# A small matmul job of the third layer in 64x64 tiles, its bias moved out of the matmuls

## The diff under test

`times` multiplies each tap in four matmuls of 64x64 tiles, one for each half of the slot (its image) and each half of the output partitions; the two images go to two banks of the pair. The bias matmuls are gone, with the diagonal they used. In their place `add_x3` takes `max(y, -c) + x` for `max(y + c, 0) + x`, so what it stores is too small by `c`. The means of the fourth layer's norm get `c` added before channel pairs are averaged (`less` in `group_stats`) and taken off again before they are applied (`less` in `group_factors`), and `c` is added to the last bias `PB2`. ACT's copy to `tb` reads 64 columns from each of two banks.

```diff
-        WTAP, WCB = 0, 3
+        WTAP = 0
+        NCB = 23
 ...
-                nc.scalar.activation(tb[:, s % 2, :], ps[:, 2 * pair("t", s), 0:P], ACT.Copy).then_inc(out_of("t", s)[0], 1)
+                u = pair("t", s)
+                nc.scalar.activation(tb[:, s % 2, :].rearrange("p (r c) -> p r c", r=BH), ps[:, 2 * u:2 * u + 2, 0:C], ACT.Copy
+                                     ).then_inc(out_of("t", s)[0], 1)
 ...
-            TS(WT[0:C, WCB, C:2 * C], ident[0:C, 0:C], BC[0:C, CB63:CB63 + 1], 0.5, ALU.mult, ALU.mult
-               ).then_inc(sem("taps_set"), 1)
+            TS(BC[:, NCB:NCB + 1], BC[:, CB63:CB63 + 1], -1.0, None, ALU.mult).then_inc(sem("ncb_set"), 1)
 ...
-            TT(BC[:, PB2:PB2 + 1], ps[:, 1, 0:1], BC[:, PB:PB + 1], ALU.add).then_inc(sem("bc_ready"), 1)
+            STT(out=BC[:, PB2:PB2 + 1], in0=ps[:, 1, 0:1], scalar=BC[:, PB:PB + 1], in1=BC[:, CB63:CB63 + 1],
+                op0=ALU.add, op1=ALU.add).then_inc(sem("bc_ready"), 1)
 ...
-                link(cp(to[:, 0, c], m[:, :, 0]))
+                if less is None:
+                    link(cp(to[:, 0, c], m[:, :, 0]))
+                else:
+                    link(TS(to[:, 0, c], m[:, :, 0], less, None, ALU.add))
 ...
+                if less is not None:
+                    link(TS(gmv[:, 0, c], gmv[:, 0, c], less, None, ALU.subtract))
 ...
-                group_stats(NORM3[g], st3, "bn3", me4, "stats4_ready")
+                group_stats(NORM3[g], st3, "bn3", me4, "stats4_ready", BC[:, CB63:CB63 + 1])
 ...
-                group_factors("c3", g, NORM3[g], gm4, "gnvar4")
+                group_factors("c3", g, NORM3[g], gm4, "gnvar4", BC[:, CB63:CB63 + 1])
 ...
-                STT(out=XBS[:, s, :], in0=unit(pair("y", s)), scalar=0.0, in1=XBS[:, s, :], op0=ALU.max, op1=ALU.add
+                if s == 0:
+                    dve.wait_ge(sem("ncb_set"), 1)
+                STT(out=XBS[:, s, :], in0=unit(pair("y", s)), scalar=BC[:, NCB:NCB + 1], in1=XBS[:, s, :], op0=ALU.max, op1=ALU.add
 ...
-                o = ps[:, 2 * open_pair("t", s), 0:P]
+                u = open_pair("t", s)
                 for t in range(3):
-                    for q in range(2):
-                        mm(o[C * q:C * (q + 1), :], sums[:, s % 2, t, :], WT[:, WC + t, :], t == 0, False)
-                for r in range(BH):
-                    last = mm(o[:, C * r:C * (r + 1)], ones[0:C, :], WT[0:C, WCB, C:2 * C], False, r == 1)
+                    for r, q in ((0, 0), (1, 1), (0, 1), (1, 0)):
+                        p, o = slice(C * r, C * (r + 1)), slice(C * q, C * (q + 1))
+                        last = mm(ps[o, 2 * u + r, 0:C], sums[p, s % 2, t, :], WT[p, WC + t, p], t == 0, t == 2)
                 last.then_inc(sem("t_mm"), 1)
 ...
-            pe.wait_ge(sem("taps_set"), 3 * BH + 1)
+            pe.wait_ge(sem("taps_set"), 3 * BH)
```

More of the change, by code:

```diff
@@ L969, in slot_stats, with group_stats @@
                                        ).then_inc(sem(done), 1)
-            def group_stats(slots, stats, done, to, ready):
+            def group_stats(slots, stats, done, to, ready, less=None):
                 dve.wait_ge(sem(done), 2 * slots.stop)
@@ L977, in group_stats, with group_factors @@
                 c, m = slice(slots.start, slots.stop), mv[:, slots.start % GS:(slots.stop - 1) % GS + 1, :]
-                link(cp(to[:, 0, c], m[:, :, 0]))
+                if less is None:
+                    link(cp(to[:, 0, c], m[:, :, 0]))
+                else:
+                    link(TS(to[:, 0, c], m[:, :, 0], less, None, ALU.add))
                 link(TT(to[:, 1, c], to[:, 0, c], to[:, 0, c], ALU.mult))
                 TT(to[:, 1, c], to[:, 1, c], m[:, :, 1], ALU.add).then_inc(sem(ready), 1)
-            def group_factors(job, g, slots, gmv, var):
+            def group_factors(job, g, slots, gmv, var, less=None):
                 dve.wait_ge(sem(job + "_mm"), g + 1)
```

## The computation

```python
def _L2_conv_ref(x, W, b):              # third layer
    y = conv(x, W, 3 taps along H) + b
    agent_sum = sum of y over W;  time_sum = sum of y over H
    g = (agent_sum + time_sum - y) / (H + W - 2) ** 0.5
    return relu(g + x)
x = x + _L2_conv_ref(_gn(x), ...)
x = x + _L3_conv_ref(_gn(x), ...)       # fourth layer; its last step adds a bias bp
```

## Where the time went without the edit

| | |
|---|---|
| runs | 960.47, 972.88, 967.46 us; median 967.46 |
| profiled execution | span 970.1 us from its first to its last instruction; no other time is listed for it |
| PE busy | 861.7 us, 89% |
| DVE busy | 671.1 us, 69% |
| ACT busy | 485.7 us, 50% |
| layers 2 and 3 from the first `times` to the last | 213.0 to 556.0 us |
| mean granted clock of TensorE | 0.946 of full speed |

### Its profile

One profiled execution on the slowest core, in us unless ns is written; L12 is line 12 of the kernel. 1 busy time (PEld: TensorE's weight loads), 2 busy tenths in 40 slices (PEclk: granted clock), 3 DMA queues, 4 the chain that ended last, 5 costly groups with the idle time before them and its releaser, 6 DMA issues.

```text
span 970.1 us, 23034 instructions
## 1 busy us (share of the span) xinstructions
PE 861.7 (89%) x9481; PEld 601.2 (62%) x9481; DVE 671.1 (69%) x1019; ACT 485.7 (50%) x618; POOL 198.2 (20%) x155
## 2 busy tenths in 40 slices
PE   5997567999988999899987788999999996999997
PEld 3665234445444454444445568999999993777775
DVE  4888676588769686877877642555566655777776
ACT  3675777876665655565643123222222213565554
POOL 2001000222212222222242000000000005666660
PEclk9998669999988999899999889999999997999999
DMA  9824002233333333211121111333333310111111
GB/s 191 178 38 49 6 11 82 106 130 128 108 122 129 125 107 137 91 25 25 27 48 24 24 66 47 117 130 129 103 128 130 130 66 1 47 61 54 54 63 67
DMA packets 48313, 80.08 MB, mean 83 GB/s; under 512 B 15328, under 2 KB 24672, under 8 KB 47200
## 3 DMA queue, kind: packets, MB, share of 16 engines
q1 hardware_dynamic: 43104, 69.86, 23.6%
q10 hardware_dynamic: 5120, 8.92, 3.7%
HBM read 59.90 MB, written 35.19 MB: 98 GB/s over the span
## 4 chain that ended last, share of the span: by engine, by line
PE 75%; DVE 11%; ACT 7%; issue 4%; POOL 1%; DMA 1%; ACTq 1%; SPq 0%; DVEq 0%; POOLq 0%
PE ps L1259 71%; PE ps L1641 2%; PE ps L1633 1%; ACT XB L621 1%; DVE st L968 1%; ACT WK L614 1%; PE ps L1362 1%; DVE RG L1117 1%; DVE WK L957 1%; ACT WK L627 1%; ACT WK L558 1%; DVE WK L888 1%; ACT RG L627 1%; ACT WK L581 1%; ACT WK L588 1%
## 5 line engine op out<-in xcount | busy, mean ns | idle before, releaser
L1259 PE MATMUL ps<-WK,RG 128*128 128x256 f32 (+2 forms) x1280 | 242.8, 387 | 10.2 <-DVE WK L888 5.0
L1259 PEld LDWEIGHTS ps<-WK,RG 128*128 128x128 f32 (+1 forms) x1280 | 226.7, 265 | 25.5 <-DVE WK L888 9.8
L1259 PE MATMUL ps<-WK,WT 64*64 64x512 f32 (+2 forms) x1216 | 188.2, 633 | 16.1 <-DVE WK L1033 6.8
L627 ACT ACTIVATE WK<-ps,BC 128x1024 f32<-128x1024 f32 x96 | 105.8, 1115 | 95.8 <-PE ps L1259 82.3
L1259 PE MATMUL ps<-RG,WT 64*64 64x512 f32 (+1 forms) x832 | 143.2, 650 | 8.8 <-DVE RG L1011 5.0
L739 ACT ACTIVATE WK<-ps 128x1024 f32<-128x1024 f32 x48 | 49.2, 1024 | 164.5 <-PE ps L1259 164.5
L1259 PEld LDWEIGHTS ps<-WK,WT 64*64 64x64 f32 (+1 forms) x1216 | 56.6, 145 | 114.2 <-issue 82.7
L627 ACT ACTIVATE RG<-ps,BC 128x1024 f32<-128x1024 f32 x96 | 105.9, 1116 | 23.9 <-PE ps L1259 23.8
L1259 PEld LDWEIGHTS ps<-WK 32*32 32x32 f32 (+2 forms) x4352 | 72.7, 145 | 50.7 <-issue 40.6
L1259 PE MATMUL ps<-WK 32*32 32x32 f32 (+2 forms) x4352 | 87.0, 236 | 14.1 <-issue 9.7
L536 POOL TENSOR_TENSOR RG<-WK,gates 128x512 f32 (+1 forms) x32 | 42.4, 1325 | 241.9 <-DVE WK L1206 232.9
(11 more groups left out here) (186 smaller groups left out, 1210.7 us busy)
## 6 DMA issues: line engine op xcount, KB each, us to landing
band_rows<-band_tables SPq DMA_DIRECT2D x64, 192.0 KB
band_rows<-band_tables SPq DMA_DIRECT2D x32, 384.0 KB
RG<-band_rows SPq DMA_DIRECT2D x16, 768.0 KB, 4.2
RG<-band_rows SPq DMA_DIRECT2D x8, 1536.0 KB, 6.5
WK<-WK ACTq DMA_DIRECT2D x64, 136.0 KB
XB<-in_x_dram SPq DMA_DIRECT2D x32, 256.0 KB, 12.4
out_dram<-WK SPq DMA_DIRECT2D x64, 128.0 KB, 2.1
band_tables<-sums SPq DMA_DIRECT2D x8, 94.5 KB
```

Of the source, the lines that this page charges most:

```text
L627: nc.scalar.activation(dst, unit(pair(job, s)), ACT.Silu, bias=BC[:, bias:bias + 1]).then_inc(out_of(job, s)[0], 1)
L1259: return nc.tensor.matmul(out, lhsT, rhs, start=start, stop=stop)
```

## A guess before measuring

PE was taken as the bound, with 15 of 16 `times` blocks on the chain of waits. Blocks save 19.6 us, less 0.5 for DVE and 2 for unseen waits: 17, so 967.46 becomes 950; range 942 to 961.

## Timing with the edit

Faster: a run takes 1.4% less time than it did.

The changed kernel took 955.52 us (median of 5 runs, 951.47 to 956.98), the kernel before 967.46 (960.47 to 972.88): ratio 0.9864, with 95% interval 0.9822 to 0.9906. That is 12 us by the medians, 13 by the ratio. It is faster, by less than 2%. The profiled execution took 951.47 us with a span of 949.2, so a run is some 2 us longer than its span.

What follows compares the result with a forecast made beforehand.

Steps and rivals of the forecast that it cites:

- within 2%: Outcome class for the whole kernel: time changes by less than 2%, 19 us; chance 0.59, against faster 0.37, slower 0.04.
- The block: PE's `times`: 24 small passes take 0.37 us; with lead and tail a full-clock block falls from 1.56, saving 1.19 us.
- Weights exposed: Rival in `times`: weight loads not hidden under passes, block 0.65 us, 4.5 us less saved, 954 us; chance 0.14.
- tiles one after another: Rival in `times`: four small tiles run serially, 0.145 us a pass, block 3.5 us, 996 us; chance 0.04.
- The base: One trace of the kernel before: span 970.1 us, 16 `times` bodies 25.80 us, execution 2.6 us above the median 967.46.
- The sum of blocks: Savings of the `times` blocks on the chain, 15 of 16, each priced by its clock: 19.6 us.
- The discount for unseen waits: A tenth, 2 us, off the 19.1 us for waits 1 us short of the chain, leaving 17.
- DVE: Extra work in `add_x3` (+0.065 us, 16 times) and `factors3` (0.18 us, 5 times): 0.5 us on the chain.
- 2.22 of the bound: Upper bound for the added `factors3` operation on DVE: 2.22 us, as a small copy took while a POOL add ran.
- Waits take it: Rival in ticks with idle PE: gain only lengthens PE's wait for DVE, 8 us kept, 959 us; chance 0.13.
- Clock: Rival in group ticks: if two keep the upper clock level, 6 us more are saved, 944 us; chance 0.09.
- Plain ticks of 20.2 us: Sign in layers 2 and 3: ticks without a norm group shorten from 21.4 to about 20.2 us.

Runs made afterwards that it cites:

- e4: Changed kernel with each tap pass of `times` moving 256 columns instead of 64, the extra ones unread: 966.65 us, ratio 0.9986.
- e2: Kernel before with the bias matmuls removed and the change's DVE work added, taps kept in 128x64 tiles of 128 columns: 955.41 us, ratio 0.9897.
- e3: Changed kernel without the third layer's bias in the rectifier and the fourth norm's means, so without DVE's extra work: 953.93 us, ratio 0.9849.
- e5: Changed kernel again without any edit, for a second trace and ratio: 957.59 us, ratio 0.9875.
- e8: Changed kernel with `edges` moved ahead of `project_out` and `norm3` on DVE in the last ticks: 947.64 us, ratio 0.9763.
- e7: Changed kernel with 128 already fulfilled waits put once ahead of the first `sums0` on PE: 955.66 us, ratio 0.982.

## Afterwards

### Why the prediction held, point by point

The forecast was 950 us, the result 955.52, inside the range; "within 2%" was its likeliest class. The mechanism was right: the block is on PE's path and got as short as said, and e4 takes the gain away again by its length alone. Part of being inside was luck. The forecast's own width was 4 us, up to 954, and the range went on to 961 for two rivals that did not come as put; what filled that part of the range were terms that the forecast had too small. By steps:

- **The block: right where nothing holds it.** 0.37 us forecast, 0.34 to 0.35 measured at full clock (0.40 behind a wait), 0.70 against 0.74 at the lower level. The einsum was the right row to take a small pass from. Lead and tail vanished as said. *Weights exposed* (0.65) and *tiles one after another* (over 1.5) did not come.
- **The base: too long.** The forecast took 25.80 us of bodies from one trace; three give 24.9, so 0.9 us of what it wanted to save was that execution's own. It also set the profiled execution 2.6 us above the median by its span of 970.1 alone; the later profiles ran 1.8 to 2.6 us longer than their spans, so it was about 5 above. That slip does not move the forecast, since the 17 us come off the median all the same.
- **The sum of blocks: too large.** The forecast's blocks of after add up to 7.1 us (12 at 0.37, two at 0.74, 0.69 and 0.45), measured 8.56. Four of them are held by ScalarE (three at 0.64, one at 0.85: 1.3 us over the forecast), and one takes 1.00 at clock 0.50, where its last passes run beside the next dense job. In a plain tick with ScalarE's 2.01 us copy close ahead, PE gives back half of what it saved. The forecast looked at ScalarE only for its copy of `times`; nothing in it said that ScalarE stood so close behind PE in the dense jobs.
- **The discount for unseen waits: mis-sized.** 2 us were taken off 19.1. The terms that the runs show: 0.9 for the base's blocks, 1.5 for blocks longer than forecast, some 1.1 for the dense jobs behind them (0.3 in four ticks of one trace and three of the other), and 1.8 at most for PE's "issue" waits (9.4 us on the mean after, 7.6 before; at the einsum alone 2.7, of which the transposes give part back). 19.6 - 5.3 = 14.3, against 12.4 measured in the stretch. The 1.9 left is below what traces of one code differ by (336.30 to 342.93). That ScalarE holds PE is shown by its release times and by e2; that the pauses take their share is argued from their sums. The forecast did say that "issue" may grow a little; it gave no number.
- **DVE: right in size, and hidden.** The groups of DVE after the change (count, busy us, mean ns, idle before), answers to the earlier trace rows:

```profile
L1107 DVE SCALAR_TENSOR_TENSOR XB<-ps,BC,XB 128x1024 f32<-128x1024 f32 x16 | 20.5, 1283 | 5.5 <-PE ps L1269 5.5
...
L997 DVE TENSOR_SCALAR gm<-gm,BC 128x4 f32<-128x4 f32 x3 | 0.7, 230 | 0.1
```

  `add_x3` rose from 1224 to 1283 ns, 0.059 us where 0.065 was forecast; the added operation of `factors3` takes 0.23, not the 2.22 of the bound. The 0.5 us taken for both is too small for e3 to show.
- **Waits take it: not as put.** PE's waits for DVE are 19.0 us after and 18.2 before. A share of the gain does go to a wait, but to ScalarE's, most of it in the first four ticks, while the rival counted the gain of plain ticks as kept.
- **Clock: no.** 0.97 and 0.96 in the two traces of the stretch after, 0.95, 0.97 and 0.96 in the three of before.
- **Plain ticks of 20.2 us: not reached in the first one,** which took 21.53 and, in e5, 20.86. By the forecast's own sign, blocks that shrink while the ticks do not, this one tick was against it; the stretch as a whole was for it.

The cross-check by e4 does not contradict the size, as far as 0.5 to 1 can: 0.78 of the 16.3 us by which the bodies shrank (24.9 - 8.6) is 12.7, of the 18.7 with lead and tail (0.17 in 14 blocks) 14.6; measured 12 to 13.

### What to carry to other kernels

Where the chain of waits runs through a block in nearly every repeat, do not price its saving at nine tenths of the length until you have looked at the second engine in those ticks: here 12 to 13 of 18.7 us came out, some two thirds. A tick that the bound engine fills for all of its 21.40 us may have another engine half a microsecond behind it. Take the base from two or three traces, since one execution may lie several us off the others with the same code. And when an engine off the bound is late for the bound one, as DVE with `sums` here, look at the order of its own list first: e8 got 10 us (4 to 17) for moving one call, about as much as the whole change.

### What the runs showed of the chip that I had not expected

TensorE pauses 0.2 to 3.5 us (the longest in e7) with no semaphore to wait for, after the same passes in both traces of one program, and 128 instructions more ahead of them move most of the places by 32 passes. Over the einsum of these kernels it is 6 to 10 us. Sixteen waits in a slot that are already fulfilled cost 6.5 us in all (3 to 10), longer pauses and waits for ScalarE included. Four 64x64 tiles with new weights for every 64-column pass cost 0.34 us for 24 passes, 14 ns each: at this size the loads lie under the passes.
